# Second layer norm of a transformer layer: both sums over x formed on GpSimd in float32, one TensorE matmul over the partitions, placed behind the first half of the key projection

## The diff under test

GpSimd sums x and the squares of x over the eight tiles, both in float32: it squares 1024 elements into a float32 scratch tile and folds x into pa and the squares into pb, and at the end folds both into the two halves of pc. Ten GpSimd instructions for each block stand where six stood; seven of the ten come behind the second half of x2, where four of the six did. TensorE makes one float32 matmul of 512 columns, in place of eight bfloat16 matmuls of 256 columns and one float32 matmul of 256. The statistics move behind the first half of the key projection on TensorE, and the variance behind the first key copy on VectorE. ScalarE takes its two steps of the norm after six exponentials of the slot and not after four. The variance lives in the second half of pc. The drain has no key projection, and its order stays.

```diff
--- before.py
+++ after.py
@@ -90,7 +90,7 @@
 
 
 
-TURNS = ("ST", "K0", "K1", "Q0", "Q1", "U0", "U1", "U2", "R1", "U3", "V0", "V1", "P0",
+TURNS = ("K0", "ST", "K1", "Q0", "Q1", "U0", "U1", "U2", "R1", "U3", "V0", "V1", "P0",
          "P1", "V2", "R2", "V3", "G", "F0", "F1", "F2", "F3")
 END = ((NBLK, "ST"), (NBLK, "P0"), (NBLK, "P1"), (NBLK, "G"), (NBLK, "F0"),
        (NBLK, "F1"), (NBLK, "F2"), (NBLK + 1, "ST"), (NBLK, "F3"), (NBLK + 1, "P0"),
@@ -155,7 +155,6 @@
         brow = S("brow", [128, PN], BF16)
         rows2 = S("rows2", [128, 128], BF16)
         identb = S("identb", [128, 128], BF16)
-        onesb = S("onesb", [128, 128], BF16)
         ones32 = S("ones32", [128, 128], F32)
         cst = S("cst", [128, 32], F32)
         worder = cst[:, 0:30].rearrange("p (a b) -> p a b", b=15)
@@ -179,12 +178,12 @@
         vr = [S(f"vr{i}", [128, 2, 1024], BF16) for i in range(2)]
         vs = [S(f"vs{i}", [128, 1024], BF16) for i in range(2)]
         x2 = [S(f"x2{i}", [128, DT * 256], F32) for i in range(2)]
-        xsq = S("xsq", [128, DT * 256], BF16)
+        xsq = S("xsq", [128, 1024], F32)
         pa = S("pa", [128, 512], F32)
         pb = S("pb", [128, 512], F32)
-        pc = S("pc", [128, 256], F32)
+        pc = S("pc", [128, 512], F32)
         m2 = S("m2", [128, 256], F32)
-        var2 = S("var2", [128, 256], F32)
+        var2 = pc[:, 256:512]
         rs2 = S("rs2", [128, 256], BF16)
         h2 = S("h2", [128, DT * 256], BF16)
         psq = S("psq", [128, 256], BF16)
@@ -414,26 +413,42 @@
             e.dma_start(wup[:], dr["wup"].ap()).then_inc(W["wup"], 16)
             for b in range(NBLK):
                 xx = x2[b % 2]
-                n = 6 * b
+                n = 10 * b
 
                 e.wait_ge(d_xo, 4 * b + 2)
+                if b == 0:
+                    e.wait_ge(d_pp, 8)
+                else:
+                    e.wait_ge(g_ln, n)
+                e.tensor_tensor(xsq[:], xx[:, 0:1024], xx[:, 0:1024], op=ALU.mult
+                                ).then_inc(g_ln, 1)
+                e.tensor_tensor(pa[:], xx[:, 0:512], xx[:, 512:1024], op=ALU.add
+                                ).then_inc(g_ln, 1)
+                e.wait_ge(g_ln, n + 2)
+                e.tensor_tensor(pb[:], xsq[:, 0:512], xsq[:, 512:1024], op=ALU.add
+                                ).then_inc(g_ln, 1)
+                e.wait_ge(d_xo, 4 * b + 4)
+                e.wait_ge(g_ln, n + 3)
+                e.tensor_tensor(xsq[:], xx[:, 1024:2048], xx[:, 1024:2048], op=ALU.mult
+                                ).then_inc(g_ln, 1)
+                e.tensor_tensor(pa[:], pa[:], xx[:, 1024:1536], op=ALU.add
+                                ).then_inc(g_ln, 1)
+                e.wait_ge(g_ln, n + 4)
+                e.tensor_tensor(pb[:], pb[:], xsq[:, 0:512], op=ALU.add
+                                ).then_inc(g_ln, 1)
+                e.wait_ge(g_ln, n + 5)
+                e.tensor_tensor(pa[:], pa[:], xx[:, 1536:2048], op=ALU.add
+                                ).then_inc(g_ln, 1)
+                e.wait_ge(g_ln, n + 6)
+                e.tensor_tensor(pb[:], pb[:], xsq[:, 512:1024], op=ALU.add
+                                ).then_inc(g_ln, 1)
+                e.wait_ge(g_ln, n + 7)
                 if b:
-                    e.wait_ge(p_st, b)
-                else:
-                    e.wait_ge(d_pp, 8)
-                e.tensor_tensor(xsq[:, 0:1024], xx[:, 0:1024], xx[:, 0:1024],
-                                op=ALU.mult).then_inc(g_ln, 1)
-                e.tensor_tensor(pa[:], xx[:, 0:512], xx[:, 512:1024],
-                                op=ALU.add).then_inc(g_ln, 1)
-                e.wait_ge(d_xo, 4 * b + 4)
-                e.tensor_tensor(xsq[:, 1024:2048], xx[:, 1024:2048], xx[:, 1024:2048],
-                                op=ALU.mult).then_inc(g_ln, 1)
-                e.tensor_tensor(pb[:], xx[:, 1024:1536], xx[:, 1536:2048],
-                                op=ALU.add).then_inc(g_ln, 1)
-                e.wait_ge(g_ln, n + 4)
-                e.tensor_tensor(pa[:], pa[:], pb[:], op=ALU.add).then_inc(g_ln, 1)
-                e.wait_ge(g_ln, n + 5)
-                e.tensor_tensor(pc[:], pa[:, 0:256], pa[:, 256:512], op=ALU.add
+                    e.wait_ge(a_r2, b)
+                e.tensor_tensor(pc[:, 0:256], pa[:, 0:256], pa[:, 256:512], op=ALU.add
+                                ).then_inc(g_ln, 1)
+                e.wait_ge(g_ln, n + 8)
+                e.tensor_tensor(pc[:, 256:512], pb[:, 0:256], pb[:, 256:512], op=ALU.add
                                 ).then_inc(g_ln, 1)
 
 
@@ -503,12 +518,8 @@
                     return
                 free_bank(e, t, "ST")
                 out = bank(t, "ST")
-                for d in range(DT):
-                    e.wait_ge(g_ln, 6 * b + (1 if d < 4 else 3))
-                    e.matmul(out[:, 256:512], onesb[:], xsq[:, d * 256:(d + 1) * 256],
-                             start=(d == 0), stop=(d == DT - 1))
-                e.wait_ge(g_ln, 6 * b + 6)
-                e.matmul(out[:, 0:256], ones32[:], pc[:], start=True, stop=True
+                e.wait_ge(g_ln, 10 * (b + 1))
+                e.matmul(out[:], ones32[:], pc[:], start=True, stop=True
                          ).then_inc(p_st, 1)
 
             def project(t, tt):
@@ -638,8 +649,8 @@
 
             def slot(t):
                 scores(t, 0)
+                keys(t, 0)
                 statistics(t)
-                keys(t, 0)
                 scores(t, 1)
                 output(t, 0, 2)
                 keys(t, 1)
@@ -682,7 +693,7 @@
                 scores(t, 15)
                 ffn(t, 3)
 
-            e.wait_ge(d_c, 4)
+            e.wait_ge(d_c, 3)
             keys(-1, 0)
             keys(-1, 1)
             queries(-1, 0)
@@ -756,7 +767,6 @@
             e.memset(epsb[:], LN_EPS).then_inc(d_c, 1)
             e.memset(tinyb[:], 1e-24).then_inc(d_c, 1)
             e.memset(ones32[:], 1.0 / 1024.0).then_inc(d_c, 1)
-            e.memset(onesb[:], 1.0 / 1024.0).then_inc(d_c, 1)
             e.memset(gd[:], 0.0).then_inc(d_c, 1)
 
             def sums(t):
@@ -810,9 +820,9 @@
                 e.wait_ge(p_st, b + 1)
                 e.tensor_copy(m2[:], src[:, 0:256]).then_inc(d_m, 1)
                 e.wait_ge(d_m, b + 1)
-                e.tensor_tensor(var2[:], m2[:], m2[:], op=ALU.mult).then_inc(d_m2, 1)
+                e.tensor_tensor(var2, m2[:], m2[:], op=ALU.mult).then_inc(d_m2, 1)
                 e.wait_ge(d_m2, b + 1)
-                e.tensor_tensor(var2[:], src[:, 256:512], var2[:], op=ALU.subtract
+                e.tensor_tensor(var2, src[:, 256:512], var2, op=ALU.subtract
                                 ).then_inc(done(t, "ST"), 1)
 
             def second_norm(t):
@@ -896,7 +906,7 @@
                     return
                 e.wait_ge(p_p, 2 * b + tt + 1)
                 if b == 0 and tt == 0:
-                    e.wait_ge(d_c, 5)
+                    e.wait_ge(d_c, 4)
                 e.tensor_copy(pl[:, tt, :], bank(t, f"P{tt}")[:, 256:PN]).then_inc(d_pl, 1)
 
             def winner(t):
@@ -1127,10 +1137,10 @@
                 if b:
                     e.wait_ge(d_h2, b)
                 read_out(e, t, "ST")
-                e.activation(var2[:], var2[:], AF.Ln, bias=epsb[:], scale=1.0
+                e.activation(var2, var2, AF.Ln, bias=epsb[:], scale=1.0
                              ).then_inc(a_l2, 1)
                 e.wait_ge(a_l2, b + 1)
-                e.activation(rs2[:], var2[:], AF.Exp, bias=0.0, scale=-0.5
+                e.activation(rs2[:], var2, AF.Exp, bias=0.0, scale=-0.5
                              ).then_inc(a_r2, 1)
 
             def squares(t, tt):
@@ -1217,9 +1227,9 @@
             exps(0, 20, 12)
 
             for t in range(1, NBLK):
-                exps(t, 0, 4)
+                exps(t, 0, 6)
                 second_norm(t)
-                exps(t, 4, 3)
+                exps(t, 6, 1)
                 queries(t, 0)
                 exps(t, 7, 2)
                 queries(t, 1)
```

## The program it belongs to

```
x = x + attention(layernorm(x))     # 8 heads, width 64 for q and k, 128 for v
x = x + ffn(layernorm(x))
_layernorm(x): m = mean(x); v = var(x); (x - m) / sqrt(v + 1e-5)      # over the 1024 features
attention: q = x@Mq, k = x@Mk, v = x@Mv
           scores = einsum('bhik,bhjk->bhij', q, k) / 8
           w = softmax(scores, axis=2)          # over the queries i
           out = einsum('bhij,bhjv->bhiv', w, v)
ffn:       x @ W.T + low-rank expert (ranks 1, 2, 4, 8) chosen by argmax of a routing product
```

## Baseline

| | |
|---|---|
| time, median of 3 runs | 889.08 us (887.66 to 889.55) |
| the profiled execution | 889.74 us; span of the core shown 888.2 us |
| busy share TensorE / ScalarE / VectorE / GpSimd | 93% / 68% / 46% / 15% |
| chain that ended last | TensorE 89%, DMA 3%, ScalarE 3%, VectorE 1% |
| TensorE's longest waits | key projection on the transpose DMA 36.9 us (2 times, at the start); scores on ScalarE 17.2 us (29 times); routing projection on VectorE 4.1 us (once, in the drain) |
| mean granted TensorE clock, cores 0 to 7 | 0.971 to 0.981 |

### Profiler output for the unedited kernel

The page is one execution under the profiler, slowest core; times in us unless marked ns, Lnnn a source line. Parts: engine busy times, 40 slices in busy tenths (PEclk is TensorE's granted clock), DMA queues, the critical chain, the costliest instruction groups (busy, mean ns, idle before and its releaser), DMA issues.

```text
span 888.2 us, 16817 instructions; the slowest of 8 cores (881.3 to 888.2 us)
## 1 busy us (share of the span) xinstructions
PE 823.0 (93%) x5256; PEld 441.4 (50%) x5256; DVE 406.7 (46%) x720; ACT 606.4 (68%) x1284; POOL 137.1 (15%) x108
## 2 busy tenths in 40 slices
PE   0549998999999999999999999999999999998996
PEld 0324533555464646455464646455464646453565
DVE  2222332546464553545464553545464553434354
ACT  0327577777777777777777777777777777779601
POOL 0010012030201212020301212120301212121230
PEclk9868797999999999999999999999999999999998
DMA  9699103023222303123232303123232302102112
GB/s 147 131 215 156 73 19 107 13 72 108 72 107 61 120 8 118 56 72 107 73 107 72 108 13 119 49 74 105 73 107 72 108 14 86 33 19 78 49 48 95
DMA packets 48995, 72.52 MB, mean 82 GB/s; under 512 B 36240, under 2 KB 37520, under 8 KB 44304
## 3 DMA queue, kind: packets, MB, share of 16 engines
q1 hardware_dynamic: 46864, 64.28, 23.7%
q0 software_dynamic: 2048, 7.17, 5.0%
HBM read 49.26 MB, written 16.78 MB: 74 GB/s over the span
## 4 chain that ended last, share of the span: by engine, by line
PE 89%; DMA 3%; ACT 3%; issue 2%; DVE 1%; SPq 0%; DVEq 0%; ACTq 0%
PE ps_x L459 15%; PE ps_o L494 14%; PE ps_m L474 13%; PE ps_m L593 12%; PE ps_o L496 12%; PE ps_m L546 7%; PE ps_m L562 6%; PE ps_m L528 4%; DMA s_h1T<-s_h1tok 3%; ACT s_E L1120 2%; PE ps_m L508 2%; PE ps_m L598 1%; PE ps_m L511 1%; DMA s_xtok<-xn 1%; PE ps_m L620 0%
## 5 line engine op out<-in xcount | busy, mean ns | idle before, releaser
L1120 ACT ACTIVATE s_E<-ps_x 128x1024 bf16<-128x1024 f32 x512 | 521.1, 1022 | 198.7 <-PE ps_x L461 198.4
L494 PE MATMUL ps_o<-s_E,s_vs 128*128 128x512 bf16 x512 | 195.4, 382 | 1.2 <-DVE s_vs L799 1.1
L496 PE MATMUL ps_o<-s_E,s_vs 128*128 128x512 bf16 x512 | 194.0, 379 | 0.0
L474 PE MATMUL ps_m<-s_wv,s_h1T 128*128 128x512 bf16 x512 | 123.2, 384 | 0.1
L593 PE MATMUL ps_m<-s_h,s_wwt 128*128 128x256 bf16 x960 | 121.6, 273 | 0.0
L459 PE MATMUL ps_x<-s_qn,s_kn 64*128 64x512 bf16 x256 | 100.6, 393 | 9.0 <-ACT s_E L1120 8.1
L459 PE MATMUL ps_x<-s_qn,s_ks 64*128 64x512 bf16 x256 | 98.2, 383 | 9.1 <-ACT s_E L1120 9.0
L424 POOL TENSOR_TENSOR s_xsq<-s_x 128x1024 bf16<-128x1024 f32 x16 | 30.3, 1892 | 494.1 <-DVE s_x L888 494.1
L593 PEld LDWEIGHTS ps_m<-s_h,s_wwt 128*128 128x128 bf16 x960 | 90.4, 98 | 25.6 <-issue 12.6
L546 PE MATMUL ps_m<-s_h1T,s_wk 128*128 128x256 bf16 x512 | 68.1, 292 | 36.9 <-DMA s_h1T<-s_h1tok 36.9
L1120 ACT ACTIVATION_READ_ACCUMULATOR s_E<-ps_x 128x1 f32 x512 | 102.3, 200 | 0.0
(11 more groups left out here) (112 smaller groups left out, 817.5 us busy)
## 6 DMA issues: line engine op xcount, KB each, us to landing
s_xtok<-xn SPq DMA_DIRECT2D x32, 512.0 KB, 4.5
s_x<-xt SPq DMA_DIRECT2D x16, 1024.0 KB, 5.0
y<-s_x SPq DMA_DIRECT2D x15, 1024.0 KB, 4.1
s_ks<-s_kn SPq DMA_DIRECT2D x32, 128.0 KB, 2.6
s_wv<-wv POOLq DMA_DIRECT2D x1, 2048.0 KB, 15.4
s_wwt<-wwt POOLq DMA_DIRECT2D x1, 2048.0 KB, 25.4
s_wk<-wk POOLq DMA_DIRECT2D x1, 1024.0 KB, 13.5
s_wq<-wq POOLq DMA_DIRECT2D x1, 1024.0 KB, 20.4
```

Of the source, the lines that this page charges most:

```text
L474: mm = e.matmul(out[:], h1T[b % 2][:, d, tt * 128:(tt + 1) * 128], wv[:, d * 1024 + s * 512:d * 1024 + (s + 1) * 512], start=(d == 0), sto ...
L494: e.matmul(ps_o[:, 0:512], w, et[:, 0:512], start=(i % 16 == 0), stop=(i % 16 == 15))
L496: e.matmul(ps_o[:, 512:1024], w, et[:, 512:1024], start=(i % 16 == 0), stop=(i % 16 == 15)).then_inc(p_o, 1)
L1120: e.activation(etile(g), ps_x[g % 2][:], AF.Exp, bias=0.0, scale=SCALE, accum_out=spart[b % 2][:, i:i + 1]).then_inc(a_e, 1)
```

## On the chip

The kernel needs nearly the same time, 0.41% less.

The changed kernel takes 885.35 us (median of 5 runs, 884.24 to 886.75) against 889.55 us before (5 runs): a ratio of 0.9959, 95% interval 0.9944 to 0.9974, all of it below 1. The profiled execution took 885.22 us; the span of its slowest core is 883.2 us.

The account below looks back on a forecast made before the run. The prediction took TensorE to bound the stretch where the change acts (89% of the chain of waits). Slots -7 us and drain +4 us sum to -3 us: 886.1 us, range 883.3 to 888.8.

Parts of the forecast that it names:

- The saving per slot: TensorE's statistics in slots t = 2 to 15: 0.93 us instead of 1.43, about 0.5 us saved each, 7 us together.
- GpSimd's longer work: After the second half of x2: 8.4 to 9.1 us instead of 4.5 to 5.4; in a steady slot nothing waits.
- the cover: Steady slot: the key projection, moved ahead, occupies TensorE until about 351.2 us, while GpSimd ends by 349.8.
- The drain: Block 14: about no change; block 15: TensorE waits 3.4 to 4.1 us for GpSimd, plus 3.5 to 4.5 in all.
- The rival: GpSimd and VectorE delay each other: second half 11.2 us, waits 0.6 per slot, 6.2 in drain; about 896 us; slower 0.12.

## Looking back

### Why the prediction was right

**Main cause.** TensorE is the limit in a slot, and the sum over partitions now costs it 0.95 us per block where it cost 1.43. With that part alone in the kernel before (one float32 matmul of 512 columns, the squares not summed), the slot period, a twelfth of twelve steady slots, fell from 49.76 to 49.25 us and the time from 889.23 to 884.94 us. With the order alone the period fell to 49.61, and the time stayed within 0.2% (888.06 us, ratio 0.9990). The whole change gives 49.17: 0.60 us per slot, of which some 0.5 is the shorter statistics and some 0.1 the order. The drain then took back 3.9 of the 8 us that the slots gave.

**The saving per slot.** The prediction priced the float32 matmul of 512 columns at 0.93 us from the 0.50 us of the 256-column one; it took 0.95. It put 0.5 us on each of fourteen slots, 7 us; the trace, cut at GpSimd's squares, gives 0.46 + 7.17 + 0.36 = 8.0 us (medians of the eight cores). What it left out is the 0.1 us of the order: from the last scores to the next, statistics and key projection took 352.62 - 349.34 = 3.28 us before and 348.58 - 345.87 = 2.71 after. The Trainium skill says in FP8 and Floating Point Precision, TensorE Precision Notes, that true float32 takes four passes through the array. The trace agrees: 512 float32 columns took 0.94 us in the drain (859.01 to 859.95), and the four times 512 bfloat16 columns of the old squares 0.88 (864.85 to 865.73). The prediction called the two records of the matmul (x2 in its row) two passes; its price came from the measured 0.50 us and does not hang on that word.

**GpSimd's longer work.** The prediction gave the second half 8.4 to 9.1 us of work and let it end 9.2 us after its start, covered by the key projection. It took 8.16 us: the float32 square costs no more than the bfloat16 one (1.89 us), and an add that does not need the result of the one before it starts 1.22 us after it. In a steady slot the sums were there 0.5 us before TensorE had finished the scores, so the key projection, which the prediction had named as the cover, covered nothing there. Nor did the longer work cost anything in a steady slot: in the old order the twelve slots took 591.03 us with the new sums on GpSimd, and 591.03 with the old ones and TensorE's one matmul.

**The step it did not see.** It argued from one steady slot. In the first slot with statistics, TensorE reaches them about 6 us after GpSimd starts, since the slot before has no feed-forward. There the moved key projection does cover: it ran at the lower clock (granted 0.50 from 148 to 150 us), 148.10 to 150.95, while GpSimd ended at 150.01. With the old order and the new sums TensorE waited 2.0 us there, and the time was 889.22 us, no better than the 889.23 before. With the new order in that slot alone it was 886.53 us, beside 886.06 us for the whole change on the same chip. The gap did no harm to the forecast, because the change had both parts: the cover, argued for a slot that did not need it, was there in the one that did. That much is luck.

Timeline after, that slot:
```profile
148.10 3.01 PE L557 MATMUL ps_m<-s_h1T,s_wk 128*128 128x256 bf16 x16
...
149.29 0.72 POOL L451 TENSOR_TENSOR s_pc<-s_pb 128x256 f32<-128x256 f32 x1
150.95 1.02 PE L522 MATMUL ps_m<-s_pc,s_ones 128*128 128x512 f32 x2
```

**The drain.** Predicted: nothing more for block 14, for block 15 a wait of 3.4 to 4.1 us, with the lower clock plus 3.5 to 4.5 in all. Measured: no wait for block 14, 2.83 us for block 15, and 32.5 us from GpSimd's last square to the end where it was 28.6: plus 3.9. The last statistics began 8.29 us after that square's start and not 5.05, so 3.2 us later; that is a little less than forecast, since GpSimd was faster. The other 0.7 us came behind them, where from the statistics to the last matmul it took 20.1 to 21.8 us on the eight cores, 19.6 on seven of them before. The lower clock shows there, but not at one place. On the core shown the feed-forward behind the wait ran at a mean granted clock of 0.56, by the windows after:
```profile
860.00:863.00 3.00, 3.00 (x18) 0.56 0.00 0
863.00:867.00 4.00, 0.60 (x3) 0.90 0.00 0
```
TensorE had stood idle for 2.83 us before it. From the statistics to the routing projection it took 8.81 us on this core, 7.56 before. On three other cores it took 10.1. On the remaining four it took 7.27, the clock not having fallen there in spite of the same wait (granted 1.00 on core 0), and the work from the routing projection on took 12.8 to 13.0 us and not 12.0. How much of the 0.7 us follows from the wait is not shown: with the new order alone, which leaves the drain as it was, that last stretch also took 13.2 us. With the bfloat16 squares and nine matmuls kept for block 15 alone, the end took 28.80 us and the kernel 882.30 us. So a change that gave 8 us in the slots kept half of it.

**The rival.** The prediction's other side was a GpSimd tail of 11.2 us, a figure that no row gave, lengthened by VectorE. It did not come: GpSimd's adds took 1.27 us as before, and the tail 8.16. The delay went the other way, onto VectorE, and TensorE's list of waits shows no new one for VectorE in the slots.

**Sum.** Predicted -3 us and 886.1 us; measured 885.35 us (-4.2), and 886.06 us in a second measurement (-2.9), each beside the kernel before. The slots gave 1 us more than forecast, the drain cost what was forecast.

### What to carry to other kernels

Where TensorE is the limit, a sum that is half done on an idle engine is worth moving if the longer tail still ends before TensorE comes for it. Check that in the first slot and in the drain as well as in a steady one: here both tails of the program, not the steady slots, decided whether the 8 us were kept. A phase that nothing covers can keep the old way for its one block, which here was worth 3 us more.

### What the runs showed of the hardware

In these traces a VectorE operation with two inputs in SBUF waits until the running GpSimd instruction has ended. Timeline after, in a steady slot:
```profile
325.55 1.27 POOL L428 TENSOR_TENSOR s_pb<-s_xsq 128x512 f32<-128x512 f32 x1
325.56 0.16 DVE L933 TENSOR_REDUCE s_wmax<-s_win 128x2 f32<-128x8 f32 x1
325.82 1.04 DVE L936 TENSOR_TENSOR s_win<-s_win,s_wmax 128x30 f32<-128x30 f32 x1
326.97 0.19 DVE L940 TENSOR_TENSOR s_win<-s_win,s_pl 128x30 f32<-128x30 f32 x1
```
The operation at line 936 works on 30 elements; it ends at 326.86, with GpSimd's at 326.82, and its like took 191 ns before the change, when GpSimd was done by then. The reduction beside it, with one input, is not held up. Over the run this line makes 11.7 of VectorE's 13 us more. The trace before already had such a wait one step earlier, where GpSimd's work fell then:
```profile
L914 DVE TENSOR_TENSOR s_lm<-s_pl,s_lmax 128x30 f32<-128x30 f32 x16 | 23.3, 1459 | 2.7 <-DVE s_lmax L909 2.6
```
That is 1459 ns for 30 elements, while GpSimd's operations kept their length. So the page before could have told which way a delay between the two would go. The Trainium skill says in SBUF — State Buffer, SBUF: two separate sides, that the two engines share a pair of ports, which one of them holds for a whole instruction, and that a VectorE operation with two SBUF inputs needs it against a GpSimd one that reads SBUF; the trace agrees for these operations.

GpSimd's square is cheap beside its adds: it took 1.89 us for 1024 elements, into bfloat16 or float32 alike, where an add of two tensors took 1.27 us for 512.
